# Decoder layer, convolution stage: one transpose set fewer on TensorE, and a new order of the steps on four engines

## The edit

The diff does four things. Gpsimd adds `acc` to its own sum in a fifth addition, and TensorE transposes that one sum (4 transposes a head) where it transposed two tiles and accumulated them (8). The load of `mid_rows` moves from three steps ahead to two steps ahead, and to the head of SyncE's step. On VectorE the aggregate of `front` moves ahead of the folds of `acc`, and `products(split, 0)` moves from right behind the folds to the end of the step. The spreads on ScalarE and the reciprocal on VectorE that start the normalisation move from the beginning of a step to the end of the step before.

```diff
--- before.py
+++ after.py
@@ -803,6 +803,10 @@
 
             def body(step):
                 early, front, split, tail, out = (step.head(d) for d in (3, 2, 1, -1, -2))
+                if front:
+                    h = sp.snap(front.n)
+                    ge(sp, S["mid_normed"], front.n - 1)
+                    sp.dma_start(mid_rows[front.parity][:], mid_v[bass.ds(h * P, P), :]).then_inc(mid_loaded[front.parity], 16)
                 if tail:
                     h = sp.snap(tail.n)
                     ge(sp, S["out_done"], tail.n)
@@ -820,8 +824,6 @@
                     ge(sp, S["ctx_turned"], early.n)
                     src = ctx_in[:, bass.ds(h * CI, CI), :].rearrange("b i c -> i b c")
                     sp.dma_start(ctx_rows[:], src).then_inc(S["ctx_loaded"], 16)
-                    ge(sp, S["mid_normed"], early.n - 1)
-                    sp.dma_start(mid_rows[early.parity][:], mid_v[bass.ds(h * P, P), :]).then_inc(mid_loaded[early.parity], 16)
                 if tail:
                     h = sp.snap(tail.n)
                     sp.wait_ge(S["out_done"], tail.n + 1)
@@ -850,9 +852,12 @@
                     t = terms[tail.parity]
                     for j, (a, b) in enumerate(((5, 4), (7, 6), (5, 8), (5, 7))):
                         if j >= 2:
-                            pool.wait_ge(S["half_summed"], tail.n * 4 + j)
+                            pool.wait_ge(S["half_summed"], tail.n * 5 + j)
                         pool.tensor_tensor(t[:, :, a * P:(a + 1) * P], t[:, :, a * P:(a + 1) * P],
                                            t[:, :, b * P:(b + 1) * P], ALU.add).then_inc(S["half_summed"], 1)
+                    pool.wait_ge(S["half_summed"], tail.n * 5 + 4)
+                    pool.tensor_tensor(t[:, :, 5 * P:6 * P], t[:, :, 5 * P:6 * P], acc[:, :, 0:P],
+                                       ALU.add).then_inc(S["half_summed"], 1)
                 if split:
                     pool.wait_ge(S["kv_hi_done"], split.n + 1)
                     pool.tensor_tensor(kv_lo[split.parity][:], pairs[split.parity][:], kv_hi[split.parity][:].bitcast(F32),
@@ -880,12 +885,12 @@
                     ins = act.activation(shift[:, w:w + 1], minus_mean[:, w:w + 1], ACT.Identity, scale=rstd[:, w:w + 1])
                 ins.then_inc(S["shift_done"], 1)
 
-            def spreads(split, out):
-
-                if split:
-                    act.wait_ge(stats_chain[0], split.n * 2 + 2)
-                if out:
-                    act.wait_ge(stats_chain[1], out.n * 2 + 2)
+            def spreads(step, front, tail):
+
+                if front:
+                    act.wait_ge(stats_chain[0], front.n * 2 + 2)
+                if tail:
+                    act.wait_ge(stats_chain[1], tail.n * 2 + 2)
                 act.activation(half_var[:], mean_var[:, :, 1], ACT.Identity, bias=minus_half_eps[:], scale=-0.5)
                 act.activation(minus_mean[:], mean_var[:, :, 0], ACT.Copy, scale=-1.0)
                 act.activation(spread[:], mean_var[:, :, 1], ACT.Sqrt, bias=eps[:]).then_inc(S["spread_done"], 1)
@@ -902,8 +907,6 @@
                     act.wait_ge(S["squares_done"], split.n + 1)
                     ge(act, S["conv_done"], split.n * 4 - 4)
                     act.activation(kv_hi[split.parity][:], pairs[split.parity][:], ACT.Copy).then_inc(S["kv_hi_done"], 1)
-                if split or out:
-                    spreads(split, out)
                 if front:
                     act.wait_ge(S["ctx_turned"], front.n + 1)
                     ge(act, S["pairs_done"], front.n * 2)
@@ -938,6 +941,8 @@
                     q = qT[split.parity]
                     act.activation(q[:, :, 0:P], src, ACT.Copy).then_inc(S["qT_out"], 1)
                     act.activation(q[:, :, P:KX], src[:, :, 0:64], ACT.Copy).then_inc(S["qT_out"], 1)
+                if front or tail:
+                    spreads(step, front, tail)
 
             act.wait_ge(S["norm_cleared"], 4)
             conv_schedule(body)(act)
@@ -966,13 +971,13 @@
                 wait_apart(dve, stats_chain[w], h.n * 2 + 1, S["dve_passed"])
                 dve.bn_aggr(mean_var[:, w, :], stats[:, w, :]).then_inc(stats_chain[w], 1)
 
-            def guess(step, conv, last):
-
-                if conv:
-                    dve.wait_ge(S["mid_normed"], conv.n + 1)
-                if last:
-                    dve.wait_ge(S["out_normed"], last.n + 1)
-                dve.wait_ge(S["spread_done"], step.n + 2)
+            def guess(step, split, out):
+
+                if split:
+                    dve.wait_ge(S["mid_normed"], split.n + 1)
+                if out:
+                    dve.wait_ge(S["out_normed"], out.n + 1)
+                dve.wait_ge(S["spread_done"], step.n + 3)
                 dve.reciprocal(rstd[:], spread[:]).then_inc(S["guess_done"], 1)
 
             def products(h, lb):
@@ -1006,11 +1011,9 @@
                                   view(k, 64, [[KX, KT], [1, 64]]), ALU.mult).then_inc(S["pairs_done"], 1)
 
             def body(step):
-                front, split, conv, tail, out, last = (step.head(d) for d in (2, 1, 0, -1, -2, -3))
+                front, split, conv, tail, out = (step.head(d) for d in (2, 1, 0, -1, -2))
                 if conv:
                     products(conv, 1)
-                if split or out:
-                    guess(step, conv, last)
                 if front:
                     dve.wait_ge(mid_loaded[front.parity], front.k * 16 + 16)
                     norm_stats(front, 0, mid_rows[front.parity][:])
@@ -1020,15 +1023,15 @@
                     products(conv, 2)
                 if conv:
                     products(conv, 3)
+                if front:
+                    norm_mean_var(front, 0)
                 if conv:
                     dve.wait_ge(S["terms_done"], conv.n * 4 + 4)
-                    ge(dve, S["acc_turned"], conv.n)
+                    ge(dve, S["half_summed"], conv.n * 5)
                     t = terms[conv.parity][:]
                     dve.tensor_tensor(acc[:], t[:, :, 0:2 * P], t[:, :, 2 * P:4 * P], ALU.add).then_inc(S["acc_folded"], 1)
                     dve.wait_ge(S["acc_folded"], conv.n + 1)
                     dve.tensor_tensor(acc[:, :, 0:P], acc[:, :, 0:P], acc[:, :, P:2 * P], ALU.add).then_inc(S["acc_done"], 1)
-                if split:
-                    products(split, 0)
                 if tail:
                     dve.wait_ge(S["acc_turned"], tail.n + 1)
                     dve.wait_ge(S["res_loaded"], tail.n * 16 + 16)
@@ -1042,10 +1045,12 @@
                     dve.wait_ge(S["z_hi_done"], out.n + 1)
                     dve.tensor_tensor(zT_lo[:], z_bank[:].rearrange("p (k t) -> p k t", k=KT), zT_hi[:].bitcast(F32),
                                       ALU.subtract).then_inc(S["z_lo_done"], 1)
-                if front:
-                    norm_mean_var(front, 0)
                 if tail:
                     norm_mean_var(tail, 1)
+                if split:
+                    products(split, 0)
+                if front or tail:
+                    guess(step, split, out)
 
             conv_schedule(body)(dve)
 
@@ -1098,14 +1103,10 @@
                 if conv:
                     convolve(conv, 3)
                 if tail:
-                    pe.wait_ge(S["half_summed"], tail.n * 4 + 4)
-                    pe.wait_ge(S["acc_done"], tail.n + 1)
+                    pe.wait_ge(S["half_summed"], tail.n * 5 + 5)
                     ge(pe, S["out_done"], tail.n)
-
                     for k in range(KT):
-                        t = terms[tail.parity][:, k]
-                        for n, rows in enumerate((t[:, 5 * P:6 * P], acc[:, k, 0:P])):
-                            ins = pe.matmul(out_bank[:, k * P:(k + 1) * P], rows, ident[:], start=(n == 0), stop=(n == 1), is_transpose=True)
+                        ins = pe.transpose(out_bank[:, k * P:(k + 1) * P], terms[tail.parity][:, k, 5 * P:6 * P], ident[:])
                     ins.then_inc(S["acc_turned"], 1)
                 if out:
                     if isinstance(out.n, int) and out.n == 0:
```

## The program it belongs to

```python
k_ = k.reshape(B, H, head_dim, L)      # B 16, H 32, head_dim 8, L 512
v_ = v.reshape(B, H, head_dim, L)
q_ = q.reshape(B, H, head_dim, L)
kv = jnp.einsum('bhil,bhjl->bijhl', k_, v_)
kv_f = jnp.fft.rfft(kv, n=fft_size)
kernel_f = jnp.fft.rfft(ssm_kernel, n=fft_size)
y = jnp.fft.irfft(kv_f * kernel_f, n=fft_size)[..., :L]
out = y + kv * D[None, None, None, :, None]
out = jnp.einsum('bijhl,bhil->bjhl', out, q_)
...
x = x + _L0_xattn_ref(ctx_2048, ctx_2048, _layernorm(x, axis=-1), L0_xattn_ssm_kernel, L0_xattn_D, 8)
```

## Where the time went without the edit

| what | value |
|---|---|
| median of three runs | 2619.35 us |
| profiled execution, its own time | 2619.35 us |
| its span in the trace | 2617.7 us |
| mean granted TensorE clock | 0.985 |
| TensorE busy in the whole span | 2494.1 us (95%) |
| 1000 to 1100 us (convolution): busy TensorE / VectorE / ScalarE / gpsimd | 92.7 / 96.6 / 68.0 / 82.9 us |
| first and last transpose of `terms` (L1108) | 807.1 and 1189.5 us |
| spacing of the starts of the transposes of L1108 | 0.11 us |
| gpsimd in one step: four sums, then kv_lo | 5.29 us, 5.18 us |
| VectorE's zT_lo of one step ends | 1013.50 us |
| SyncE then issues zT_hi, zT_lo, res_rows at | 1013.53, 1014.07, 1014.96 us |
| SyncE issues mid_rows in that step at | 1019.18 us |

### Its profile

How to read it: one execution, slowest core, us unless ns; L and a number is a source line. 1 busy time by engine, 2 the same in 40 slices (tenths; PEclk the granted TensorE clock), 3 DMA queues, 4 the chain that set the end, 5 groups by cost and what they waited for, 6 DMA issues and landing times.

```text
span 2617.7 us, 42517 instructions
## 1 busy us (share of the span) xinstructions
PE 2494.1 (95%) x14728; PEld 2109.7 (81%) x14728; DVE 1120.2 (43%) x2009; ACT 1135.5 (43%) x2836; POOL 712.8 (27%) x675
## 2 busy tenths in 40 slices
PE   6999999999968999996999999999999999999998
PEld 5778788788848988895888888888888888888887
DVE  5555655555549999994312211221222112211221
ACT  4666766666656666664322222222222222222222
POOL 3444344343327888880000000000830000000000
PEclk8999999999989999997999999999999999999999
DMA  6575657566634555554411101110321011101100
GB/s 146 85 125 88 123 87 113 100 109 108 98 86 129 172 169 170 163 161 165 135 51 65 65 14 51 65 65 19 127 97 65 20 45 65 65 23 43 65 17 16
DMA packets 129939, 233.64 MB, mean 89 GB/s; under 512 B 12312, under 2 KB 20792, under 8 KB 129824
## 3 DMA queue, kind: packets, MB, share of 16 engines
q1 hardware_dynamic: 125104, 223.12, 35.1%
q0 software_dynamic: 2560, 8.39, 1.0%
q10 hardware_dynamic: 2160, 0.53, 0.1%
HBM read 131.18 MB, written 50.50 MB: 69 GB/s over the span
## 4 chain that ended last, share of the span: by engine, by line
PE 53%; DVE 0%; DMA 0%; SPq 0%; issue 0%; ACT 0%; DVEq 0%
PE moe_bank L744 18%; PE moe_bank L745 18%; PE moe_bank L746 18%; DMA w_stage<-in_w 0%; DVE w_lo L1375 0%; SPq L1246 0%; DVE x_rows L1406 0%; SPq L1234 0%; ACT w_hi L1305 0%; DVE tile_sum L1338 0%; PE moe_bank L1418 0%; SPq L1242 0%; DVE logit_sums L1335 0%; DVE numbers L1332 0%; DVE chosen L1344 0%
## 5 line engine op out<-in xcount | busy, mean ns | idle before, releaser
L1389 DVE TENSOR_TENSOR h_lo<-hid,h_hi 128x512 fp32r<-128x512 f32 x256 | 183.2, 715 | 1075.1 <-ACT h_hi L1323 1075.1
L1319 ACT ACTIVATE hid<-moe_bank,b_cols 128x512 f32<-128x512 f32 x256 | 176.6, 690 | 1021.6 <-PE moe_bank L746 1021.6
L744 PE MATMUL moe_bank<-z_hi,w_hi 128*128 128x512 f32 x1024 | 399.4, 390 | 3.0 <-DVE w_lo L1375 3.0
L745 PE MATMUL moe_bank<-z_lo,w_hi 128*128 128x512 f32 x1024 | 399.3, 390 | 0.0
L746 PE MATMUL moe_bank<-z_hi,w_lo 128*128 128x512 f32 x1024 | 399.2, 390 | 0.0
L744 PE MATMUL moe_bank<-w_hi,h_hi 128*128 128x512 f32 x1024 | 398.5, 389 | 0.0
L745 PE MATMUL moe_bank<-w_lo,h_hi 128*128 128x512 f32 x1024 | 398.4, 389 | 0.0
L746 PE MATMUL moe_bank<-w_hi,h_lo 128*128 128x512 f32 x1024 | 398.3, 389 | 0.0
L744 PEld LDWEIGHTS moe_bank<-z_hi,w_hi 128*128 128x128 f32 x1024 | 192.8, 188 | 43.0 <-issue 3.0
L746 PEld LDWEIGHTS moe_bank<-z_hi,w_lo 128*128 128x128 f32 x1024 | 193.0, 188 | 40.2
L745 PEld LDWEIGHTS moe_bank<-z_lo,w_hi 128*128 128x128 f32 x1024 | 192.7, 188 | 40.1
(11 more groups left out here) (181 smaller groups left out, 4678.4 us busy)
## 6 DMA issues: line engine op xcount, KB each, us to landing
q_stack<-r_hi SPq DMA_DIRECT2D x64, 256.0 KB, 5.0
k_stack<-r_hi SPq DMA_DIRECT2D x64, 256.0 KB, 6.1
z_hi<-zT_d SPq DMA_DIRECT2D x16, 1024.0 KB, 7.6
z_lo<-zT_d SPq DMA_DIRECT2D x16, 1024.0 KB, 9.8
x_rows<-x_d SPq DMA_DIRECT2D x16, 1024.0 KB, 9.4
x_in<-in_x SPq DMA_DIRECT2D x16, 512.0 KB, 4.6
q_stack<-r_lo SPq DMA_DIRECT2D x32, 256.0 KB, 6.8
k_stack<-r_lo SPq DMA_DIRECT2D x32, 256.0 KB, 7.8
```

The lines of the kernel that those rows point to most:

```text
L744: pe.matmul(out, lhs[0], rhs[0], start=first, stop=False)
L745: pe.matmul(out, lhs[0], rhs[1], start=False, stop=False)
L1319: act.activation(hid[:, j % 2, :], h_bank[j % 4][:], ACT.Gelu_apprx_tanh, bias=b1_cols[:, e, j:j + 1]).then_inc(h_bank_free, 1)
L1389: dve.tensor_tensor(h_lo[:, j % 2, :], hid[:, j % 2, :], h_hi[:, j % 2, :].bitcast(F32), ALU.subtract).then_inc(h_low, 1)
```

## On the chip

The edit cost 1.7% of the run time.

The changed kernel takes 2663.08 us, the median of four runs (2661.42 to 2666.98), against 2619.89 us before: a ratio of 1.0167, 95% interval 1.0149 to 1.0184. It is 43 us slower; 2659 us was predicted, with a range of 2638 to 2678. The profiled execution took 2667.22 us, its span is 2665.5 us, and the mean granted TensorE clock is 0.981 (0.985 before).

The account below looks back on a forecast made before the run. Two rings, over product 0 (6.65, 3.25, 2.07, 1.35 us plus handing over and slowed fold) and the mid_rows load, bound the step: 1.1 to 1.4 us more on about 30 steps, 1 or 2 us at the start; 2659 us, 2638 to 2678.

Parts of the forecast that it names:

- Neither TensorE nor gpsimd sets the pace: Convolution stage: VectorE and TensorE lose no time to gpsimd, whose queue grows from 10.5 to about 11.8 us a step.
- up to 0.3 us slowed beside gpsimd: Convolution stage, VectorE: a fold running beside gpsimd takes up to 0.3 us longer, a term in the product 0 sum.
- The ring over product 0: Convolution stage: lag 2 waits for the moved product 0, closing a loop through lag 3 and folds, 13.4 to 13.7 us.
- The ring over the late load: Convolution stage: mid_rows loads behind the zT stores in the step that reads it, landing 2.8 us, about 13.6 us a step.
- The saving has no taker: Convolution stage: TensorE's four dropped transposes, 0.44 us a head, gain nothing unless VectorE's few tenths of idle shrink.
- The start: Start of the convolution stage: 1 or 2 us more, as the first mid_rows comes a step later.

## Review

### Why the prediction was right in time and sign, and where its reasons fell short

The kernel got 43 us slower (2663.08 against 2619.89 us); 2659 us, in a range of 2638 to 2678, had been forecast. Point by point:

- **The main cause.** The fifth addition lengthened gpsimd's queue, and gpsimd's queue together with VectorE's two folds of `acc` was already as long as the step. The convolution stage takes one head a step, and a step went from 12.44 to 13.64 us (medians); 31 steps of it are 40.9 of the 47.8 us between the two traces. Three parts of the change each lengthen a different loop, and the longest loop counts, so they do not add up: the fifth gpsimd addition with its four transposes alone gives a kernel of 2659.80 us (typical step 13.61), the moved product 0 alone 2661.53 us (13.49), and the moved load alone 2674.63 us (14.35, and less in the whole change, where the moved product fills part of the wait: about 13.3 us by an estimate, 14.35 less product 0's 1.3 us plus 0.2 us for an aggregate that moved in). By the trace gpsimd's loop (its additions, its subtraction kv_lo, then VectorE's folds) is the longest in the whole change, by a tenth of a microsecond: in 29 of 32 steps the first fold of `acc` is held until kv_lo is over, and the loop takes 13.62 us in the step shown.
- **"Neither TensorE nor gpsimd sets the pace": wrong, the step that failed.** I compared gpsimd's 11.8 us of work with a step of 12.3 us and found room. But two VectorE instructions, the folds of `acc`, which have both inputs in SBUF, did not run beside it: the first fold ends 1.08 us after kv_lo, wherever it started, while the products, with one input in PSUM, kept their 2.60 us beside kv_lo. So what has to fit in a step is gpsimd's time plus 1.9 us of folds. That was 12.32 us before, as long as VectorE's own work: it closed without slack in 21 of 30 heads. With the fifth addition it is 13.62 us. Three measurements stand behind it. The addition with its four transposes alone costs 39 us. With the addition cut to an eighth of its columns (0.33 us instead of 1.28; the rest of `acc` is left out) they cost 14 us. With gpsimd allowed to start before the folds the time stays, at 2664.35 us: in 20 of 30 loops only 0.4 us came back, as the two stretch each other, and in nine of the others the folds ran behind a gpsimd addition and took 3.9 us instead of 1.9.
- **The fold was taken as "up to 0.3 us slowed beside gpsimd": the sign of this loop, misread.** A fold of 1.55 us instead of 1.22, as in one step of the kernel before, I priced as a small surcharge. Its size says only how far VectorE came ahead of gpsimd; with the fifth addition and the four transposes alone the fold took 2.8 to 2.9 us in most steps.
- **The ring over product 0 (product 0, then lags 2 and 3 on TensorE, product 3, the folds, and round again): right.** Forecast 13.4 to 13.7 us a step; with that move alone the typical step was 13.49 us, and VectorE waited 1.67 us for lag 3 in the step shown.
- **The ring over the late load (the zT stores, the load of mid_rows, its statistics, the pairs, products 2 and 3, the folds): there, its landing right, its length 0.3 us too long.** Forecast 2.8 us to land and about 13.6 us a step (its terms add up to 13.7). In the changed kernel the load landed in 2.7 us, and VectorE waited 38 us in 27 steps for it. But VectorE's links follow each other closer than their rounded sum, the ring is about 13.3 us by the estimate above, and VectorE waited another 14 us for lag 3 behind the load. It is not needed for the slowdown: with the load put back the kernel took 2664.58 us.
- **The saving has no taker: right.** Four transposes of 0.11 us a head went away and nothing got shorter; TensorE waits 53 us for product 0 instead.
- **The start: not borne out.** 1 or 2 us were forecast, as the first load comes a step later. The first fold did come 2.8 us later, but 2.6 of these lie ahead of the convolution stage, where the last matmul of the attention stage already starts at 766.97 instead of 764.33 us; 0.2 us are the stage's own.

So the forecast was near because the ring over product 0, which it did see, is nearly as long as the loop that it missed. That was luck. Had the change been the fifth addition alone, the same reasoning gave 2610 to 2620 us, and the measured time was 2659.80 us. What stays open is the effect of the moved spreads and of the moved aggregate by themselves: these parts were not run alone. With the load put back VectorE waited 24 us for ScalarE ahead of the pairs, against 0.7 us in the whole change. The 4.1 us behind the last fold are not explained either.

### What to carry to other kernels

Before calling gpsimd's queue off the path, add to its time all VectorE instructions that read both inputs from SBUF: where the sum is the step (here 13.6 us; 13.2 us where gpsimd did not have to wait for the folds), gpsimd sets the pace. The trace shows it only as a VectorE instruction of uneven length that ends a fixed time after gpsimd's. When a change makes several loops about equally long, taking one part back shows nothing; add each part alone to the kernel before instead. A load that moves behind a store of the same step is on the path with its issue and its landing, here 4.0 us, and only other work of the reader hides part of it: with the load moved alone VectorE idled about 2.5 us a step.

### What the runs showed of the hardware that was not expected

- The exclusion is nearly whole and has a constant tail. A fold of 1.22 us that starts 0.2 to 3.2 us before kv_lo's end ends 1.07 to 1.10 us after it, in every such step of all nine traces. Where it started in the last 0.1 us it ran its usual 1.22 us. VectorE instructions with one operand in PSUM ran beside kv_lo at their usual length (2.60 us for six).
- With gpsimd allowed to start before the folds, the waiting fold still gets in ahead of gpsimd's next instruction once kv_lo is over: it ends 1.09 us after kv_lo, and gpsimd's four additions take 6.71 us instead of 5.29.
- A gpsimd addition of 64 elements a partition took 0.33 us, one of 512 took 1.28 us.
- With the fifth addition cut to an eighth in the changed kernel, TensorE idled 2.6 us a step for product 0 (1.8 us in the whole change), and in five steps its granted clock fell behind that idle time (0.56 over 11 us in one of them); such a step took 17.6 to 17.9 us instead of 13.5. So a shorter loop elsewhere did not make the kernel faster: 2674.85 us, four runs from 2659.19 to 2681.06, against 2663.08 us.
